# Reordering the first attention, the first heads and the gate of a four-layer transformer kernel

### Which function is being tuned?

```python
x = x + tanh(g_xattn[0]) * mix(layernorm(x))        # attention = softmax((ctx Wq'+bq)(ctx Wk'+bk)'), x_m = LN(x) @ attention'
x = x + tanh(g_ffn[0])   * swiglu(layernorm(x))     # (silu(gate) * up) @ w_down, inner width 2048
x = x + tanh(g_xattn[1]) * cross(layernorm(x), ctx) # 16 heads of 128, RMS norm on q and k, softmax, Wo
x = x + tanh(g_ffn[1])   * experts(layernorm(x))    # top 2 of 8 experts by logits xf @ gate_w, plus a shared one (2 groups)
```

### What does the change do?

In layer 0 the projections run context chunk by context chunk over all three parts, one part of the keys is rounded by VectorE, the first energies pass is in two column halves, and the later passes go by token tile. The first V tile is loaded, rounded and split in halves of 512 columns. The layer norm's transposes and the mix are interleaved otherwise. In layer 2 both halves of the second query pair run before the first head (one of them in the output bank), their transposes move into head 0, and the last V task moves behind them; it reads its stationary operand from a copy (`LAST_ROWS`) which GpSimd makes, since the context's tile is overwritten by then. GpSimd takes the power for this pair before the next split. `out_product` waits for the head's low part only before its third product. In layer 3 VectorE adds epsilon, the gate's hi and lo weights stand side by side as one stationary operand of 16 columns (two products in place of three, and the halves summed after the transpose), and the split of the bias b2 moves from head 8 into the experts.

```diff
-FIRST_RELEASES[14] = [("Wo", 4), ("Wq", 7)]
+FIRST_RELEASES[14], SECOND_RELEASES[14] = [("Wo", 4)], [("Wq", 7)]
...
         def ln_rsqrt(pool, k, t):
-            pool.wait_ge(ln_mv, T * k + t + 1)
-            nc.gpsimd.tensor_scalar(VE[:, t:t + 1], MV[:, t, 1:2], EPS, None, ALU.add).then_inc(ln_ve, 1)
+            if k < 3:
+                pool.wait_ge(ln_mv, T * k + t + 1)
+                nc.gpsimd.tensor_scalar(VE[:, t:t + 1], MV[:, t, 1:2], EPS, None, ALU.add).then_inc(ln_ve, 1)
...
+                    stationary = LAST_ROWS[:, k % 2, c, :] if task == GAP_FILL[7] else x[:, c, rows]
...
+        def query_bank(p, t):
+            return O_BANK if (p, t) == (1, 1) else Q_BANK
...
+                    if i == 0:
+                        sp.dma_start(RAW[:, raw_of(0)[0], 0:512], tile_source(tile)[:, 0:512]).then_inc(first_ld, 16)
+                        sp.dma_start(RAW[:, raw_of(0)[0], 512:TILE], tile_source(tile)[:, 512:TILE]).then_inc(raw_ld[raw_of(0)[0]], 16)
+                        continue
...
-                nc.gpsimd.memset(B2_RAW[:, :], 0.0).then_inc(b2_zero, 1)
...
-                tile_lo(pool, nc.gpsimd, 0)
+                raw = RAW[:, raw_of(0)[0], :]
+                pool.wait_ge(first_hi, 1)
+                nc.gpsimd.tensor_tensor(W_lo[:, 0, 0:512], raw[:, 0:512], f32(W_hi[:, 0, 0:512]), ALU.subtract)
+                pool.wait_ge(w_hi, 1)
+                nc.gpsimd.tensor_tensor(W_lo[:, 0, 512:TILE], raw[:, 512:TILE], f32(W_hi[:, 0, 512:TILE]),
+                                        ALU.subtract).then_inc(w_lo[0], 1)
...
                         if which[0] == ("d", SWIGLU_GROUPS - 2):
+                            nc.gpsimd.tensor_copy(LAST_ROWS[:, :, :, :], CP.rearrange("p k (c n) -> p k c n", c=CC)[:, :, :, 3 * P:S]).then_inc(
+                                last_rows, 1)
...
                 query_rms(0)
                 tile_after(("Wq", 0))
+                pool.wait_ge(kv_mm, kv_at(GAP_FILL[7]) + 1)
+                nc.gpsimd.memset(B2_RAW[:, :], 0.0).then_inc(b2_zero, 1)
+                query_rms(1)
                 tile_after(("V", 3))
                 for h in range(H):
-                    if h % 2 and h + 1 < H:
+                    if h > 1 and h % 2 and h + 1 < H:
                         query_rms((h + 1) // 2)
...
-                tile_hi(act, 0)
+                raw = RAW[:, raw_of(0)[0], :]
+                act.wait_ge(first_ld, 16)
+                nc.scalar.activation(W_hi[:, 0, 0:512], raw[:, 0:512], ACT.Copy).then_inc(first_hi, 1)
+                act.wait_ge(raw_ld[raw_of(0)[0]], 16)
+                nc.scalar.activation(W_hi[:, 0, 512:TILE], raw[:, 512:TILE], ACT.Copy).then_inc(w_hi, 1)
...
                 copy_queries(1, 0)
                 square_queries(1, 0)
+                copy_queries(1, 1)
                 for h in range(H):
...
                     if h == 0:
-                        copy_queries(1, 1)
+                        split_queries(1)
                         square_queries(1, 1)
+                        kv_scalar(act, GAP_FILL[7])
...
+                dve.wait_ge(a_qk_mm, 2)
+                j, cols, bank = QK_PARTS[1]
+                nc.vector.tensor_scalar(QKh[:, j, cols], PS[:, bank, cols], BIAS[j], None, ALU.add).then_inc(a_k_hi, 1)
...
                 kv_vector(dve, GAP_FILL[6])
-                kv_vector(dve, GAP_FILL[7])
                 query_sums(1, 0)
                 for h in range(H):
                     if h:
                         head_lo(h - 1)
+                    if h == 1:
+                        kv_vector(dve, GAP_FILL[7])
                     probs_lo(h, 0)
-                    if h == 0:
-                        probs_lo(0, 1)
                     if h + 1 < H:
                         for t in range(T):
                             maximum(h + 1, t)
-                    if h:
-                        probs_lo(h, 1)
+                    probs_lo(h, 1)
                     if h + 1 < H:
                         normalise(h + 1)
+                    if h == 0:
+                        queries_lo(1)
...
                     ln_stats(dve, 3, t)
+                    dve.wait_ge(ln_mv, T * 3 + t + 1)
+                    nc.vector.tensor_scalar(VE[:, t:t + 1], MV[:, t, 1:2], EPS, None, ALU.add).then_inc(ln_ve, 1)
...
+                pe.wait_ge(wa_hi, 1)
+                pe.wait_ge(ctx_hi, 1)
+                for part in range(3):
+                    project(part, WAh, CTh, 0)
+                pe.wait_ge(wa_lo, 1)
+                for part in range(3):
+                    project(part, WAl, CTh, 0)
+                pe.wait_ge(ctx_lo, 1)
+                for part in range(3):
+                    project(part, WAh, CTl, 0)
+                pe.wait_ge(ctx_hi, 2)
+                project(0, WAh, CTh, 1)
+                project(0, WAl, CTh, 1)
+                project(1, WAh, CTh, 1)
+                project(2, WAh, CTh, 1)
+                pe.wait_ge(ctx_lo, 2)
+                project(0, WAh, CTl, 1).then_inc(a_qk_mm, 1)
+                for part in (1, 2):
+                    project(part, WAl, CTh, 1)
+                    project(part, WAh, CTl, 1).then_inc(a_qk_mm, 1)
...
+                pe.wait_ge(a_qk_hi, 1)
+                pe.wait_ge(a_k_hi, 1)
                 for t in range(SC):
+                    energies(t, QKh, QKh, slice(0, S // 2))
+                pe.wait_ge(a_qk_hi, 2)
+                for t in range(SC):
+                    energies(t, QKh, QKh, slice(S // 2, S))
+                pe.wait_ge(a_qk_lo, 1)
+                for t in range(3):
+                    energies(t, QKl, QKh, slice(0, S))
+                pe.wait_ge(a_qk_lo, 3)
+                energies(0, QKh, QKl, slice(0, S)).then_inc(a_e_mm, 1)
+                energies(3, QKl, QKh, slice(0, S))
+                for t in range(1, SC):
+                    energies(t, QKh, QKl, slice(0, S)).then_inc(a_e_mm, 1)
+                for t in range(2):
+                    kv_products(pe, ("V", 0, t), (0, 1))
+                for t in range(2):
+                    kv_products(pe, ("V", 0, t), (2,)).then_inc(kv_mm, 1)
+                for t in (2, 3):
                     kv_tensor(pe, ("V", 0, t))
...
-                kv_tensor(pe, GAP_FILL[7])
                 queries(1, 0)
+                queries(1, 1)
...
                     if h + 1 < H:
                         scores(h + 1)
-                    if h + QUERY_LEAD < H:
+                    if h and h + QUERY_LEAD < H:
                         queries((h + QUERY_LEAD) // 2, (h + 1) % 2)
...
                     if h == 0:
+                        queries_t(1)
+                        kv_tensor(pe, GAP_FILL[7])
                         heads_out(0)
...
+                        for x in (XTh, XTl):
+                            last = nc.tensor.matmul(PS[0:2 * E, GT_BANK, rows], GW[:, c, :], x[:, c, rows],
+                                                    start=c == 0 and x is XTh, stop=c == DC - 1 and x is XTl)
```

More of the change, by code:

```diff
@@ L170, in build @@
         GATE_RAW = sb("GATE_RAW", [P, DC, E])
+        with nc.sbuf_tensor("LAST_ROWS", [P, 2, CC, P], F32R) as LAST_ROWS:
+            pass
         B2_RAW = sb("B2_RAW", [B2_ROWS, D])
@@ L369, in kv_products @@
                 for c in range(CC):
-                    last = nc.tensor.matmul(PS[:, KV_BANK[kv_at(task)], :], x[:, c, rows], w[:, c * 512:(c + 1) * 512],
+                    stationary = LAST_ROWS[:, k % 2, c, :] if task == GAP_FILL[7] else x[:, c, rows]
+                    last = nc.tensor.matmul(PS[:, KV_BANK[kv_at(task)], :], stationary, w[:, c * 512:(c + 1) * 512],
                                             start=c == 0 and k == 0, stop=c == CC - 1 and k == 2)
@@ L406, in kv_tensor @@
             bank = KV_BANK[n]
+            if task == GAP_FILL[7]:
+                pe.wait_ge(last_rows, 1)
             if task in (("V", 0, 2), ("V", 0, 3)):
@@ L491, in build @@
               for s in range(2)]
-        GWh, GWl = (KT[:, 4096 + 32 * k:4096 + 32 * (k + 1)].rearrange("p (c e) -> p c e", c=DC) for k in range(2))
+        GW = KT[:, 4096:4096 + DC * 2 * E].rearrange("p (c e) -> p c e", c=DC)
+        GWh, GWl = GW[:, :, 0:E], GW[:, :, E:2 * E]
         B2, GT = KT[0:B2_ROWS, 5120:5632], KT[0:B2_ROWS, 6144:6144 + N]
@@ L512, in build @@
         GS = SQ[:, 50:66].rearrange("p (t e) -> p t e", t=T)
-        LGT = SQ[0:E, 128:128 + N]
+        LGT = SQ[0:2 * E, 128:128 + N]
         LMAX, GSUM = SQ[:, 66:68], SQ[:, 68:70]
@@ L539, in _ @@
                         sp.dma_start(GATE_RAW[:, :, :], gate_in).then_inc(gate_ld, 16)
+                    if tile == ("Wo", 2):
                         sp.wait_ge(b2_zero, 1)
@@ L631, in _ @@
                 nc.scalar.activation(TG[:, :], COLS[:, 0:4], ACT.Tanh).then_inc(tanh_done, 1)
-                for n, (j, cols, bank) in enumerate(QK_PARTS):
+                for n in (0, 2):
+                    j, cols, bank = QK_PARTS[n]
                     act.wait_ge(a_qk_mm, n + 1)
```

(78 more changed lines are left out.)

22 lines of the change are left out of this document (10 added, 12 removed).

### What did one profiled run look like?

One profiled execution on the slowest core, in us unless ns is written; L12 is line 12 of the kernel. 1 busy time (PEld: TensorE's weight loads), 2 busy tenths in 40 slices (PEclk: granted clock), 3 DMA queues, 4 the chain that ended last, 5 costly groups with the idle time before them and its releaser, 6 DMA issues.

```text
span 323.9 us, 5472 instructions; the slowest of 8 cores (322.6 to 323.9 us)
## 1 busy us (share of the span) xinstructions
PE 313.5 (97%) x2005; PEld 279.4 (86%) x2005; DVE 228.5 (71%) x406; ACT 217.8 (67%) x374; POOL 149.7 (46%) x110
## 2 busy tenths in 40 slices
PE   6899999999999999999999999999999989999996
PEld 5787899989989989888779999998988879899995
DVE  3697668655653654959688888898998556966754
ACT  3596776675676675668768687787776666856541
POOL 2426783295298395470634362543315443253410
PEclk9999999999999999999999999999999999999999
DMA  4923327736527636160230412203200523575701
GB/s 99 267 76 111 131 68 194 211 117 191 179 85 194 164 103 198 66 177 20 68 130 2 130 67 66 100 33 130 67 0 6 161 95 98 168 238 165 238 8 65
DMA packets 11312, 37.92 MB, mean 117 GB/s; under 512 B 1531, under 2 KB 1787, under 8 KB 11286
## 3 DMA queue, kind: packets, MB, share of 16 engines
q1 hardware_dynamic: 11142, 37.32, 37.8%
q10 hardware_dynamic: 144, 0.26, 0.2%
HBM read 37.05 MB, written 0.52 MB: 116 GB/s over the span
## 4 chain that ended last, share of the span: by engine, by line
PE 81%; DVE 6%; ACT 4%; DMA 3%; issue 2%; POOL 2%; SPq 0%; ACTq 0%
PE PS L138 20%; PE PS L139 19%; PE PS L140 19%; PE PS L370 12%; PE PS L1258 4%; PE PS L416 2%; DVE XN L991 2%; PE PS L1177 2%; DMA RAW<-ctx_t 2%; DMA RAW<-wkv 1%; POOL W_lo L287 1%; ACT W_hi L282 1%; ACT PS L730 1%; DVE NMAX L974 1%; PE PS L1237 1%
## 5 line engine op out<-in xcount | busy, mean ns | idle before, releaser
L287 POOL TENSOR_TENSOR W_lo<-RAW,W_hi 128x1024 fp32r<-128x1024 f32 x38 | 92.4, 2437 | 84.8 <-ACT W_hi L282 83.4
L282 ACT ACTIVATE W_hi<-RAW 128x1024 fp32r<-128x1024 f32 x68 | 71.4, 1056 | 15.4 <-PE PS L140 7.8
L138 PE MATMUL PS<-XTh,W_hi 128*128 128x256 f32 x200 | 56.9, 285 | 0.1
L140 PE MATMUL PS<-XTh,W_lo 128*128 128x256 f32 x200 | 56.6, 283 | 0.0
L139 PE MATMUL PS<-XTl,W_hi 128*128 128x256 f32 x200 | 56.6, 283 | 0.0
L287 DVE TENSOR_TENSOR W_lo<-RAW,W_hi 128x1024 fp32r<-128x1024 f32 x30 | 40.2, 1346 | 15.9 <-ACT W_hi L282 15.4
L138 PEld LDWEIGHTS PS<-XTh,W_hi 128*128 128x128 f32 x200 | 38.3, 192 | 1.1 <-DVE XTl L355 0.5
L139 PEld LDWEIGHTS PS<-XTl,W_hi 128*128 128x128 f32 x200 | 38.3, 192 | 0.6
L140 PEld LDWEIGHTS PS<-XTh,W_lo 128*128 128x128 f32 x200 | 38.3, 192 | 0.0
L370 PE MATMUL PS<-W_hi,CTX_OR_PROBS 128*128 128x512 f32 x128 | 34.9, 396 | 0.0
L730 ACT ACTIVATE PS<-PS,NB,RQ 128x512 f32<-128x512 f32 x32 | 24.0, 749 | 12.6 <-DVE NB L980 12.6
(11 more groups left out here) (170 smaller groups left out, 750.5 us busy)
## 6 DMA issues: line engine op xcount, KB each, us to landing
RAW<-wb SPq DMA_DIRECT2D x24, 512.0 KB, 4.0
RAW<-wd SPq DMA_DIRECT2D x20, 512.0 KB, 3.8
RAW<-wc SPq DMA_DIRECT2D x16, 512.0 KB, 3.8
RAW<-wkv SPq DMA_DIRECT2D x8, 512.0 KB, 4.9
X<-x SPq DMA_DIRECT2D x2, 256.0 KB, 6.0
RAW<-wa SPq DMA_DIRECT2D x1, 256.0 KB, 3.6
RAW<-ctx_t ACTq DMA_DIRECT2D x1, 256.0 KB, 4.0
RAW<-ctx_t SPq DMA_DIRECT2D x1, 256.0 KB, 5.4
```

Of the source, the lines that this page charges most:

```text
L138: nc.tensor.matmul(out, a_hi, b_hi, start=first, stop=False)
L140: return nc.tensor.matmul(out, a_lo, b_hi, start=False, stop=last)
L282: nc.scalar.activation(W_hi[:, i % RING, :], RAW[:, slot, :], ACT.Copy).then_inc(w_hi, 1)
L287: ops.tensor_tensor(W_lo[:, i % RING, :], RAW[:, raw_of(i)[0], :], f32(W_hi[:, i % RING, :]), ALU.subtract).then_inc(w_lo[LO_ON_VECTOR[i]], 1)
```

### What were the times without the change?

| | |
|---|---|
| times of three runs | 325.04, 326.58, 356.86 us; median 326.58 |
| profiled execution | 325.62 us, span 323.9 us on its slowest core |
| spans of the eight cores | 322.6 to 323.9 us |
| TensorE | 313.5 us busy, 97% of the span, 2005 matmuls |
| TensorE weight loads | 279.4 us, 86% |
| VectorE, ScalarE, GpSimd | 228.5 us (71%), 217.8 us (67%), 149.7 us (46%) |
| granted TensorE clock | 0.999 or 1.0 of full speed on every core |
| TensorE busy, 0 to 8 us | 5.33 us of 8 |
| TensorE busy, 8 to 16 us | 7.04 us of 8 |
| TensorE busy, 60 to 140 us | 80.00 us of 80 |
| TensorE busy, 150 to 170 us | 18.38 us of 20 |
| TensorE busy, 248 to 264 us | 14.24 us of 16 |

### What did the forecast say?

TensorE was taken as the bound almost everywhere (97% of the span). Gains of 1.8, 1.0, 0.3 and 0.5 us sum to 3.6, plus perhaps 0.3: 326.6 becomes about 322.7 us, range 320.0 to 325.8.

### Faster or slower?

Change in run time: -0.83%.

| | before | after |
|---|---|---|
| median of 13 runs each | 325.12 us | 322.79 us |
| lowest | 324.93 us | 320.68 us |
| ratio, 95% interval | | 0.9917, 0.989 to 0.9944 |
| span of the profiled execution's slowest core | 323.9 us | 322.3 us |
| median over all cores of all executions | 323.0 us | 318.6 us |

A forecast was written before the change was run, and what follows sets the result against it.

The forecast's parts named there:

- Layer 0: At the kernel's start: halving the first weight tile and reordering the projections were to win 1.8 us for the stage.
- The reordering: At the start: with the context chunk outermost, fewer projections remain behind the second chunk and energies start about 1.1 us sooner.
- The step on the tile: First weight tile at the start: halving it lets half of rounding and residual overlap the transfer, about 1.7 us.
- First heads: At the first heads: early power, early queries and one V task kept for the gap win 1.0 of 1.6 us idle.
- Epsilon on VectorE: Before the experts: a 0.33 us hop and 0.21 us on GpSimd become one short VectorE operation, winning 0.3 us.
- the stacked gate: At the gate: dropping 8 of 24 narrow logit products wins an estimated 0.5 us.
- the later wait for a head's low part: At the heads' output product: waiting later for the head's low half wins perhaps 0.3 us.
- The last step: Whole kernel: the summed gains, 3.6 us plus perhaps 0.3, come off its time, 326.6 to about 322.7 us.
- The counter-case: First heads: moved evacuations and shared query bank lengthen waits, early gain is lost, about 327.5 us; no chance of its own.

### Why was the prediction close, and where its steps were off?

The change made the kernel 0.83% faster (ratio 0.9917, interval 0.989 to 0.9944; 325.12 us to 322.79 us). The main cause: fewer waits of TensorE at the first heads. Computing the second query pair ahead of the first head, moving the last V task behind it and taking the pair's GpSimd power ahead of a 2.4 us split are together worth 2.2 us on the median core; put alone on the kernel before, these edits took the time from 325.45 to 323.43 us. How much each of them gave was not tried. The edits of layer 0 are worth 0.9 us on the median core, the small late edits 1.4 us. The whole change is worth 4.4 us there, 323.0 to 318.6 us. Of these, 1.9 us are given back because the time is that of the slowest of eight cores, and after the change one of them usually misses the full clock once: in 10 of 13 executions, against 10 of 31 before. The slowest core went from 323.6 to 321.1 us.

The forecast was 322.7 us, and 322.79 us were measured. That is closer than its steps deserve. It set out from 326.6 us, the median of three runs, where 325.1 to 325.4 us is the level; the gain it forecast was 3.9 us, and 2.3 to 2.6 us came. A start that was 1.2 to 1.5 us too high and a gain that was 1.3 to 1.6 us too large cancelled each other, which is luck.

- Layer 0, where halving the first weight tile and reordering the projections were forecast to bring 1.8 us. This part alone gave 0.9 us. The reordering did what was forecast of it, if less: the energies, forecast to begin 1.1 us sooner, began 0.7 us sooner (median of eight cores), and a wait of 0.25 us ahead of the mix went. The step on the tile was off: the chain through it was read on the core on which the tile's rounding began latest. It began at 11.23 us there, and at 9.56 to 10.43 us on five of the eight cores, where TensorE did not wait for the tile at all; on the other three it waited 0.17 to 0.40 us. In the time even the 0.9 us do not show: with layer 0 as before and all the rest changed the kernel took 322.66 us.
- First heads, forecast 1.0 us of 1.6 us idle. The query pair with its edits, alone, gave 2.2 us. The step that failed was to take the drawn idle time as the ceiling. Between the first transposes of head 0 and of head 3, drawn idle time fell by 1.25 us on a core on which that stretch became 2.17 us shorter.
- Epsilon on VectorE, the stacked gate and the later wait for a head's low part, forecast 0.3, 0.5 and 0.3 us. Together they and the moved bias split gave 1.4 us. For the gate the traces agree: products follow each other every 0.06 us, so 8 fewer are 0.48 us. What the forecast left out is the head in which VectorE had split the bias (0.68 us), 6.78 us from transposes to transposes before and 6.43 us after.
- The last step, one core's gain equals the kernel's gain: this one failed. It forecast 3.9 us for the time from gains of 3.9 us on a core; 4.4 us on the median core became 2.5 us on the slowest. TensorE runs dummy products at the start, until the inputs land, and at the layer norm ahead of the experts. With 11 in place of 9 at the start no core of 40 stood more than 1.25 us above the median by a late start (12 of 104 with 9) and the kernel took 321.77 us; with 10 in place of 7 at the layer norm as well, no core's mean clock was below 1.0 and it took 321.18 us, with a ratio to before of 0.986 (0.9836 to 0.9884). So five more dummy products bring back most of what the slowest core had given away: it stood 2.5 us above the median core, and stands 0.8 us above it with them.
- The counter-case, that moved evacuations and the shared query bank would make the first heads wait longer, did not happen. The added copy and memset on GpSimd cost nothing that shows: with these edits alone the first head's transposes came at 149.37 us on core 6, and at 149.31 us before, and the stretch behind them shrank by 2.18 us.

The late start is a miss of the clock and not of the inputs. On the late cores the eighteen projections took 4.6 to 4.9 us in place of 3.05, after 0.61 to 1.03 us of idle time between warm-up and first product. With 11 warm-up products, a core whose weights landed at 5.91 us, later than on any of the late cores (5.35 to 5.77 us), took 3.07 us. The pause by itself does not decide it: with only layer 0 changed and 9 warm-up products, a core with weights at 5.90 us and a pause of 1.02 us took 3.04 us. Its clock had risen at 5.65 us, before the pause; on the late cores it rose at 10.3 to 10.6 us, after the projections had begun. The Trainium skill, "TensorE: Matmul & The Clock Gate", section "The HAM clock gate (the "warmup" mystery)", says that the number of slow products at the start varies between runs of one kernel, that the penalty is below 1% of a typical span, and that one should not fit a model to one such number. The trace agrees with the first two, in that late and early cores ran the same kernel and 2.2 us of 318 us is 0.7%; but 2.2 us is also as large as the measured gain of this change.

What stays open: whether the new order makes a late start more frequent (12 of 104 cores in 9 of 13 executions, against 13 of 248 cores in 10 of 31 executions before, and 4 of 80 cores with layer 0 alone); why the clock rises early on some cores and late on others of one execution; and which of the late edits brought the fall of the clock ahead of the experts. It appears only in kernels that have them (19 of 248 cores with 7 dummy products there, against none of 384 in kernels without these edits), but the longest drawn gap there is shorter than before, 0.89 us against 1.03 us, so that gap alone does not tell. That filling it took the fall away rests on 0 of 40 cores against 4 of 40. Whether more dummy products would have helped the kernel before was not tried; its slowest core stood only 0.6 us above its median core. For the executions that were not traced, that a late core was late by the clock is inferred from the same 2 us.

### What carries over to other kernels?

When every core runs the same program and the slowest one counts, read the spans of all cores before and after: here 4.4 us on the median core were 2.5 us on the slowest, since misses of 1.4 to 2.5 us each on 15 of 104 cores were paid in 10 of 13 executions. Where TensorE's idle time is small, measure between two equal landmarks instead of adding up drawn gaps. After shortening a stage, try again how many dummy products it wants: five more were worth 1.6 us here.

### What was not expected of the hardware?

- The clock column of the profile is 1.00 ahead of the first clock record, even where the durations show the lower level (282 ns and 415 ns for the median product of the same line on two cores).
- A pause of 0.61 to 1.03 us in TensorE's work at the start went with a full clock some 4 to 6 us later than on other cores of the same execution. Pauses as long did not always cost that: before the change core 7 paused for 1.00 us between its second and third projection and the next sixteen products took 2.64 us, and with layer 0 alone changed core 7 paused for 1.02 us and its eighteen took 3.04 us.
- The clock fell ahead of the experts on core 3 and not on core 1, though both came there at the same time (257.34 and 257.40 us) and out of the same gap (0.89 and 0.90 us).
